# A top-k key feed-forward stage: sums moved off VectorE, residual added in PSUM, wider weighing, another order of work

### What is the reference?

```python
def _layernorm(x, axis=-1, eps=1e-05):
    m = jnp.mean(x, axis=axis, keepdims=True)
    v = jnp.var(x, axis=axis, keepdims=True)
    return (x - m) / jnp.sqrt(v + eps)
...
    q = (x @ Wq + bq).reshape(-1, N_HEADS, D_KEYS)
    q1, q2 = (q[..., :HALF], q[..., HALF:])
    s1 = jnp.einsum('bhc,hnc->bhn', q1, keys[:, 0])
    s2 = jnp.einsum('bhc,hnc->bhn', q2, keys[:, 1])
    s1t, i1 = lax.top_k(s1, TOP_K)
    s2t, i2 = lax.top_k(s2, TOP_K)
    all_scores = (s1t[..., :, None] + s2t[..., None, :]).reshape(-1, N_HEADS, TOP_K * TOP_K)
    all_idx = (i1[..., :, None] * N_KEYS + i2[..., None, :]).reshape(-1, N_HEADS, TOP_K * TOP_K)
    scores, best = lax.top_k(all_scores, TOP_K)
    indices = jnp.take_along_axis(all_idx, best, axis=-1)
    w_d = w_down[indices]
    w_u = w_up[indices]
    inner = jnp.einsum('bd,bhkd->bhk', x, w_d)
    vals = jax.nn.relu(inner) * jax.nn.softmax(scores, axis=-1)
    out = jnp.einsum('bhk,bhkd->bd', vals, w_u)
...
h = h + _L0_ffn_ref(_layernorm(h, axis=-1), L0_ffn_Wq, L0_ffn_bq, L0_ffn_keys, L0_ffn_w_down, L0_ffn_w_up)
```

### What does the change do?

The sums of the layer norm are taken by ScalarE (an identity and a square, each with an accumulator), one step earlier than before; GpSimd turns them into mean and deviation. The sum of the softmax, its reciprocal (as a power of -1) and the product are GpSimd's, in front of its split of the weights into three bf16 parts. The residual rows are multiplied with the identity by TensorE into the same PSUM tile as the projection, and ScalarE copies the tile out. One `weigh` instruction takes both halves of the tokens (1024 elements a partition instead of 512), but for the last unit. The score products are cut into 256 columns. The lists of TensorE, ScalarE and VectorE are put in another order: one-hot groups 0 and 1 directly follow one another, the search for key numbers is in two halves, and the ranks are not interleaved with weighing any more.

```diff
@@ -1368,8 +1370,12 @@
                 if k:
                     upto(pe, s_taken, fr, k)
                 c, f = k // 2, k % 2
-                nc.tensor.matmul(WK[:], zT[:, par, c * TP:c * TP + TP], wc[:, 512 * f:512 * f + 512], start=True, stop=False)
-                nc.tensor.matmul(WK[:], ones[:], bias[:, 512 * f:512 * f + 512], start=False, stop=True).then_inc(s_ready.sem, 1)
+                for q in range(2):
+                    nc.tensor.matmul(WK[:, 256 * q:256 * q + 256], zT[:, par, c * TP:c * TP + TP],
+                                     wc[:, 512 * f + 256 * q:512 * f + 256 * q + 256], start=True, stop=False)
+                    mm = nc.tensor.matmul(WK[:, 256 * q:256 * q + 256], ones[:],
+                                          bias[:, 512 * f + 256 * q:512 * f + 256 * q + 256], start=False, stop=True)
+                mm.then_inc(s_ready.sem, 1)
...
@@ -1412,11 +1418,13 @@
                     upto(pe, aa_taken[0], n, aa_taken[0].per)
                     upto(pe, half_weighed, n, 1)
                     upto(pe, added, n, 0)
+                    pe.wait_ge(hr_loaded[par], 16 * (n // 2 + 1))
                 else:
                     upto(pe, aa_taken[1], n, aa_taken[1].per)
+                nc.tensor.matmul(OT[:, c * DIM:c * DIM + DIM], ident[:], hr[:, par, c, :], start=True, stop=False)
                 for k in range(NP):
                     mm = nc.tensor.matmul(OT[:, c * DIM:c * DIM + DIM], act_in[:, par, k, c * TP:c * TP + TP], wu[:, k, :],
-                                          start=(k == 0), stop=(k == NP - 1))
+                                          start=False, stop=(k == NP - 1))
                 if c == 1:
                     mm.then_inc(out_ready.sem, 1)
...
@@ -1431,17 +1439,38 @@
                     project(n - 1, 1 - par, 0)
                 turn_cols(n, n + 1 if has1 else n)
                 if behind:
-                    inner(n, par, range(INNER[-2], INNER[-1]))
                     project(n - 1, 1 - par, 1)
-                for u in range(UNITS):
-                    weights(n, u)
-                    if has2:
-                        if u == 1:
-                            turn_z(n + 2)
-                        elif 2 <= u < 6:
-                            scores(n + 2, par, u - 2)
-                    if has1 and u >= 2:
-                        inner(n + 1, 1 - par, range(INNER[u - 2], INNER[u - 1]))
+                    inner(n, par, range(15, 16))
+                weights(n, 0)
+                weights(n, 1)
+                if has2:
+                    turn_z(n + 2)
+                if has1:
+                    inner(n + 1, 1 - par, range(0, 4))
+                weights(n, 2)
+                weights(n, 3)
+                if has2:
+                    scores(n + 2, par, 0)
+                if has1:
+                    inner(n + 1, 1 - par, range(4, 5))
+                if has2:
+                    scores(n + 2, par, 1)
+                if has1:
+                    inner(n + 1, 1 - par, range(5, 6))
+                if has2:
+                    scores(n + 2, par, 2)
+                if has1:
+                    inner(n + 1, 1 - par, range(6, 7))
+                if has2:
+                    scores(n + 2, par, 3)
+                weights(n, 4)
+                weights(n, 5)
+                if has1:
+                    inner(n + 1, 1 - par, range(7, 14))
+                weights(n, 6)
+                weights(n, 7)
+                if has1:
+                    inner(n + 1, 1 - par, range(14, 15))
...
@@ -1455,6 +1484,27 @@
                                               bias=shift[:, c:c + 1])
                 zz.then_inc(z_done.sem, 1)
 
+            def add_rows(fr, par):
+                if fr:
+                    upto(act, nmean_done, fr - 1, 1)
+                for c in range(2):
+                    last = nc.scalar.activation(junk[:, c], hx[:, par, c, :], ACT.Identity, accum_out=sums[:, c:c + 1])
+                last.then_inc(sums_done.sem, 1)
+
+            def add_squares(fr, par):
+                upto(act, nmean_done, fr, 1)
+                if fr:
+                    upto(act, veps_done, fr - 1, 1)
+                act.sem_inc(spare, 1)
+                for c in range(2):
+                    last = nc.scalar.activation(junk[:, 2 + c], hx[:, par, c, :], ACT.Square, bias=nmean[:, c:c + 1],
+                                                accum_out=squares[:, c:c + 1])
+                last.then_inc(squares_done.sem, 1)
+
+            def copy_out(n, par):
+                upto(act, out_ready, n, 1)
+                nc.scalar.copy(hr[:, par].rearrange("p c d -> p (c d)"), OT[:, 0:2 * DIM]).then_inc(added.sem, 1)
...
             for n, pair, par, has1, has2, behind in steps(act):
                 copy_cols(n, par)
+                if has2:
+                    normalise(n + 2, par)
+                if n + 3 < NS:
+                    act.wait_ge(hx_loaded[1 - par], 16 * ((n + 3) // 2 + 1))
+                    add_rows(n + 3, 1 - par)
+                    add_squares(n + 3, 1 - par)
                 if behind:
-                    relu(n, par, range(INNER[-2], INNER[-1]))
+                    copy_out(n - 1, 1 - par)
+                    relu(n, par, range(15, 16))
                 if has2:
-                    act.wait_ge(hx_loaded[par], pair * 16 + 32)
-                    normalise(n + 2, par)
                     copy_z(n + 2, par)
...
+                if has1:
+                    key_numbers(n + 1)
+                    exps(n + 1)
+                    relu(n + 1, 1 - par, range(7, 15))
+            copy_out(NS - 1, (NS - 1) % 2)
...
@@ -1534,17 +1603,6 @@
             def then(ins, fr):
                 mark(ins)
                 met(fr)
-
-            def statistics(fr, par):
-                upto(dve, mv_done, fr, 0)
-                for c in range(2):
-                    V.bn_stats(stats[:, c, :], hx[:, par, c, :]).then_inc(stats_done.sem, 1)
-                upto(dve, stats_done, fr, 2)
-                upto(dve, shift_done, fr, 0)
-                dve.sem_inc(spare, 1)
-                for c in range(2):
-                    agg = V.bn_aggr(mv[:, c, :], stats[:, c, :])
-                agg.then_inc(mv_done.sem, 1)
...
@@ -1604,24 +1664,13 @@
             def add_up(fr):
                 met(fr)
                 mark(V.tensor_tensor(half[:, 0:4], pick[:, 0:4], pick[:, 4:8], ALU.add))
-                upto(dve, exp_done, fr, 1)
-                V.tensor_reduce(esum[:, 0, :], ex[:, 1], axis=AX.X, op=ALU.add).then_inc(dve_step.sem, 1)
-                n_step[0] += 1
-                upto(dve, dve_step, fr, n_step[0] - 1)
+                met(fr)
                 mark(V.tensor_tensor(half[:, 4:6], half[:, 0:2], half[:, 2:4], ALU.add))
-                upto(dve, dve_step, fr, n_step[0] - 1)
-                V.reciprocal(esum[:, 1, :], esum[:, 0, :]).then_inc(dve_step.sem, 1)
-                n_step[0] += 1
-                upto(dve, dve_step, fr, n_step[0] - 1)
+                met(fr)
                 mark(V.tensor_tensor(got[:].rearrange("p d r -> p (d r)"), half[:, 4], half[:, 5], ALU.add))
 
             def places(fr):
 
-                upto(dve, dve_step, fr, n_step[0] - 1)
-                V.tensor_tensor(wcol[:].rearrange("p (c k h) -> p c h k", c=2, k=TK),
-                                ex[:, 1].rearrange("p (c h) k -> p c h k", c=2),
-                                esum[:, 1, :].rearrange("p (c h o) -> p c h o", c=2, o=1).to_broadcast([TP, 2, HEADS, TK]),
-                                ALU.mult).then_inc(weights_done.sem, 1)
...
@@ -1657,31 +1706,23 @@
                                 iota[:].rearrange("p (o n) l -> p o n l", o=1).to_broadcast([128, TG // TL, 128, TL]),
                                 ALU.is_equal).then_inc(hot_done.sem, 1)
 
-            def weigh(n, par, u, some=(0, 1)):
+            def weigh(n, par, u, lo=0, hi=2):
                 slot, t0 = u % 2, u * UNIT
                 if u == 0:
                     upto(dve, inner_taken, n, NP // 2)
                 upto(dve, aa_ready[slot], n, u // 2 + 1)
-                for c in some:
-                    sl = act_in[:, par, :, c * TP + t0:c * TP + t0 + UNIT]
-                    last = V.tensor_tensor(sl, sl, AA[slot][c][:].rearrange("p (t n) -> p n t", n=NP), ALU.mult)
-                if c == 1:
+                sl = act_in[:, par].rearrange("p n (c t) -> p n c t", c=2)[:, :, lo:hi, t0:t0 + UNIT]
+                last = V.tensor_tensor(sl, sl, AA[slot][:, lo:hi, :].rearrange("p c (t n) -> p n c t", n=NP), ALU.mult)
+                if hi == 2:
                     last.then_inc(aa_taken[slot].sem, 1)
-                elif u == UNITS - 1:
+                else:
                     last.then_inc(half_weighed.sem, 1)
 
-            def add_back(n, par):
-                upto(dve, out_ready, n, 1)
-                hp = hr[:, par].rearrange("p c d -> p (c d)")
-                V.tensor_tensor(hp, hp, OT[:, 0:2 * DIM], ALU.add).then_inc(added.sem, 1)
...
```

(161 more changed lines are left out.)

33 lines of the change are left out of this document (15 added, 18 removed).

### What does the profiler show before the change?

How to read it: one execution, slowest core, us unless ns; L and a number is a source line. 1 busy time by engine, 2 the same in 40 slices (tenths; PEclk the granted TensorE clock), 3 DMA queues, 4 the chain that set the end, 5 groups by cost and what they waited for, 6 DMA issues and landing times. The chain is left out here.

```text
span 7831.7 us, 210914 instructions
## 1 busy us (share of the span) xinstructions
PE 6593.8 (84%) x81726; PEld 5036.9 (64%) x81726; DVE 6650.3 (85%) x24235; ACT 3258.4 (42%) x6997; POOL 1886.3 (24%) x2655
## 2 busy tenths in 40 slices
PE   8798899889999989547777777678898898899898
PEld 8566666666666666335555555457777777777777
DVE  1688877887777778689999999879999999999998
ACT  0355555555555555335555555422222222222221
POOL 0222222222222222234444444410110110111010
PEclk9799998998998999768888888879999999999898
DMA  7434343343333444000000000000000000000000
GB/s 209 51 52 61 55 56 52 58 59 56 52 52 52 54 57 58 14 4 5 5 5 5 5 5 5 18 23 11 11 9 11 11 9 11 11 9 11 11 9 9
DMA packets 335660, 245.52 MB, mean 31 GB/s; under 512 B 36150, under 2 KB 333401, under 8 KB 334332
## 3 DMA queue, kind: packets, MB, share of 16 engines
q1 hardware_dynamic: 334716, 232.82, 18.2%
HBM read 61.50 MB, written 13.04 MB: 10 GB/s over the span
## 5 line engine op out<-in xcount | busy, mean ns | idle before, releaser
L580 DVE TENSOR_REDUCE negmax<-S 99x4 f32<-99x788 f32 x1024 | 997.6, 974 | 412.0 <-PE S L344 408.9
L467 ACT ACTIVATE probs<-ST 99x792 f32<-99x792 f32 x1024 | 850.4, 830 | 713.3 <-PE ST L354 701.5
L1393 PE MATMUL f_IN<-f_zT,f_wd 128*128 128x256 f32 x3200 | 827.5, 406 | 0.6 <-ACT f_act L1470 0.6
L1405 PE MATMUL f_AA<-f_hotp,f_hot 64*128 64x32 bf16 x38400 | 549.6, 175 | 281.9 <-DVE f_act L1667 234.7
L1405 PEld LDWEIGHTS f_AA<-f_hotp,f_hot 64*128 64x128 bf16 x38400 | 513.1, 94 | 383.1 <-issue 365.7
L344 PE MATMUL S<-ks,qs 96*99 96x198 bf16 x4096 | 597.2, 272 | 188.6 <-DMA ks<-parts 134.4
L1418 PEld LDWEIGHTS f_OT<-f_wu,f_act 128*128 128x128 f32 x6400 | 732.4, 192 | 6.0 <-issue 0.9
L1418 PE MATMUL f_OT<-f_wu,f_act 128*128 128x128 f32 x6400 | 732.9, 275 | 0.8 <-issue 0.8
L344 PEld LDWEIGHTS S<-ks,qs 96*99 96x99 bf16 x4096 | 409.4, 136 | 447.6 <-DVE negmax L580 160.9
L1393 PEld LDWEIGHTS f_IN<-f_zT,f_wd 128*128 128x128 f32 x3200 | 596.0, 198 | 147.5 <-issue 50.8
L879 PE MATMUL a_SC<-a_kT,a_qm 128*128 128x198 f32 (+1 forms) x1716 | 501.0, 458 | 197.9 <-ACT a_kT L957 173.9
(11 more groups left out here) (185 smaller groups left out, 12874.3 us busy)
## 6 DMA issues: line engine op xcount, KB each, us to landing
qs<-parts SPq DMA_DIRECT2D x768, 99.0 KB, 3.9
ks<-parts SPq DMA_DIRECT2D x768, 99.0 KB, 4.6
xbuf<-x_in SPq DMA_DIRECT2D x64, 588.0 KB, 4.5
f_hx<-tokens SPq DMA_DIRECT2D x50, 128.0 KB, 3.2
f_hr<-tokens SPq DMA_DIRECT2D x50, 128.0 KB, 3.2
out<-f_hr SPq DMA_DIRECT2D x50, 128.0 KB, 1.8
qs<-mrows SPq DMA_DIRECT2D x256, 9.3 KB
tokens<-h SPq DMA_DIRECT2D x64, 49.5 KB
```

The lines of the kernel that those rows point to most:

```text
L467: A.activation(probs[:, p].rearrange("p h k w -> p h (k w)"), ST[:, :, 0:2 * W], ACT.Exp, scale=float(HD) ** -0.5).then_inc(st_taken, 1)
L580: V.tensor_reduce(negmax[:, j, :, 2 * p:2 * p + 2].rearrange("p q h -> p h q"), S[:, :, 0:2 * W].rearrange("p h (q k) -> p h q k", q=2)[:, ...
L1393: mm = nc.tensor.matmul(IN[k % 2][:, m * STEP:m * STEP + STEP], wd[:, 2 * k + m, :], zT[:, par, :], start=True, stop=True)
L1405: mm = nc.tensor.matmul(AA[slot][c][:, t * NP:t * NP + NP], hot[64 * c:64 * c + 64, g % 2, tt // TL, :, tt % TL], hotp[64 * c:64 * c + 64, ...
```

### How fast was the old version?

| | |
|---|---|
| the profiled execution | span 7831.7 us (executions without the profiler: 7790.76 to 7829.71) |
| whole kernel, busy | TensorE 6593.8 us (84%), VectorE 6650.3 us (85%), ScalarE 3258.4 us (42%), GpSimd 1886.3 us (24%) |
| VectorE, mean of one, 6500 to 7700 us | layer-norm statistics (L1541) 275 ns x2 a step, aggregates (L1546) 166 ns x2, softmax sum (L1608) 277 ns, reciprocal (L1613) 244 ns, softmax weights (L1621) 383 ns, residual (L1676) 414 ns, weighing (L1667) 681 ns x16, wide one-hot (L1656) 2284 ns x4 |
| GpSimd, mean of one, same stretch | a subtraction of 128x128 (L1757) 454 ns, a cast of 128x128 (L1755) 290 ns, pow of 128x2 (L1746) 720 ns |
| ScalarE, mean of one, same stretch | 128x128 activation (L1454) 483 ns, 128x256 copy out of PSUM (L1460) 372 ns |

### What did the forecast say?

VectorE's list was taken to bound the feed-forward step: 50.8 us of work falls to some 49, a step of about 49.4 us. Saving 4.0 us 49 times, about 195 us, gives 7620 us, range 7560 to 7705.

### Did it help?

Change in run time: +2.4%.

The changed kernel takes 8003.56 us (median of 4 runs, 7977.46 to 8006.0) against 7807.23 us for the kernel before beside it (7790.76 to 7829.71, 4 runs). The ratio is 1.0237 with a 95% interval of 1.02 to 1.0274: slower by about 196 us, where 7620 us were forecast.

A forecast was written before the change was run, and what follows sets the result against it.

The forecast's parts named there:

- So VectorE's list sets the new step.: Feed-forward stage: VectorE's list, about 50.8 us of work a step, falls to some 49 us and bounds a 49.4 us step.
- The forecast's own terms: VectorE's savings a step: statistics and aggregates 0.7, softmax work 0.7, residual 0.33, merged weighing 0.5, ranks giving back 0.4 us.
- statistics, residual and wide weighing: VectorE's list: statistics and aggregates save 0.7 us a step, the residual 0.33, seven merged weighing pairs perhaps 0.5.
- Sum, reciprocal and softmax product: VectorE's list: these softmax instructions leave it, saving 0.7 us a step.
- The ranks: VectorE's list: no longer interleaved with weighing, they give back about 0.4 us a step.
- TensorE's list takes about 46 us, and the residual adds about 0.5.: TensorE's step without the 5.25 us stand and some 2 us of slower running: about 46 us, plus 0.5 for the residual.
- The wait for one-hot group 3: TensorE waits about 2 us a step for this group from VectorE, off the limit.
- The rival with GpSimd and VectorE side by side: GpSimd's work beside the last one-hot group slows both: group 3 doubled, 54 us a step, 7850 us; slower had chance 0.04.

### Why was the prediction wrong?

**The main cause.** The change adds more to TensorE's list than it takes off its waits for VectorE: it cuts the score products in two and puts the weighing units in pairs, and inside a pair TensorE stands until instructions have been loaded. In each of the 50 steps TensorE's work (the time from the start of one group of instructions to the next, without idle time) rose from 48.0 to 51.5 us and its stands (idle time for which the profile names no releaser) from 0.6 to 3.3 us, while its waits for VectorE fell only from 4.6 to 2.3: 53.25 becomes 57.03 us, 189 us in 50 steps. Kernels with one part of the change each divide the 196 us. The moved sums, the residual on TensorE and the wide weighing alone, in the old order, took 7827 us against 7806: about +20 us. Cutting the score products into 256 columns on top of that took 7925 us: +98 us. The new order on top of both gives the 8003.56 us: +78 us. Taken the other way round, whole score products gave the changed kernel 90 us back. So two things of about equal size are the loss: the score pieces and the new order.

**What in the new order costs.** It puts the weighing units (96 matmuls each) in pairs, 192 small matmuls and as many weight loads without anything slower between them. Pairing the units in the kernel before, and nothing else, cost 126 us (7936.87 against 7810.8 us) and raised the stands from 0.62 to 2.87 us a step; setting them apart in the changed kernel removed every stand at a weighing unit and gave 72 us. Between 5300 and 7700 us of the changed kernel 109 of 111 distances from one stand to the next are within 2 of a multiple of 127 matmuls (most often 126, 253 to 255, 507 and 762), so the stands lie on a fixed grid of the instruction stream, not at a place of the program. A matmul and its weight load are two instructions. The page of the profile shows the stream being loaded while the kernel runs:

```profile
q8 instruction: 613, 10.04, 0.6%
```

10.04 MB in 613 packets are 16.4 KB each. The Trainium skill, "Runtime: NRT & Kernel Launch", section "Instruction fetch mechanics", says that instructions are refilled in 16 KiB blocks of 256. By that rule a block ends every 128 matmuls with their loads, and the trace nearly agrees: between 5300 and 7700 us this queue moved 329 packets for 41814 matmuls, one for 127. Its single packets, as the trace records them, tie the stands to it. In the step shown two packets land at 7055.72 and 7071.14 us, and the two stands end at 7057.12 and 7072.47 us. All 103 stands at weighing units end 1.2 to 1.6 us after such a landing, and so do all 274 in the six other kernels that have any. The same section of the Trainium skill calls the cost of crossing a block mostly hidden; here it is not hidden inside a pair, where 75 of 103 stands last 1 to 2.2 us, and the measurement decides.

Which crossings stand is shown only in part. Before 75 of the 103 stands the last 127 matmuls, nearly all of them weighing work, had passed in under 2 us (192 take 2.57 us), so a block used up quickly is the usual case; before 28 they had taken longer. How long the slower work between two units takes matters too: with the units apart it took 1.6 us or more everywhere, and there were no stands. In the variant with the scores whole and one-hot group 3 early as well, it took 1.1 us between the last two units, 127 matmuls passed in 2.9 us, and 17 short stands of 0.17 to 0.88 us were left. The new order gives back part of the loss, since it shortens TensorE's waits for VectorE from 3.9 to 2.3 us a step.

**"So VectorE's list sets the new step."** This step failed. VectorE's work was forecast at about 49 us a step and measured 49.9 (from 50.8 before, both between 6000 and 7000 us), but its waits rose from 2.2 to 6.7 us. So the saving was only 0.9 us, and it went into waiting. The forecast's own terms add up to 2.6 us, which would be 48.2 us of work and not 49. Of these terms statistics, residual and wide weighing came out about as stated (0.64, 0.33 and 0.53 us). Sum, reciprocal and softmax product left the list with 0.59 us, but they had stood between three small additions that each need the one before: these take 1.97 us a step by themselves and took 1.23 with the others between. The ranks did not get 0.4 us shorter either; their first two instructions went from 0.56 to 0.81 us.

**"TensorE's list takes about 46 us, and the residual adds about 0.5."** This term was mis-sized, and the loss lies here. It assumed that the full clock would return with the removed wait, that the pairs would run at the pace of single units, and it left out the score pieces. Measured are 51.5 us of work and 3.3 us of stands. The pieces cost 1.8 us a step, since each brings its own bias matmul (two of 0.21 us for one of 0.31) and the two take longer than the whole (0.63 us a piece, 1.06 for the whole); where the clock is low they cost more. The residual costs 0.64. The low clock stays, since several shorter stands took the place of one long wait: the granted clock went from 0.92 to 0.90 in the stretch from 7000 to 7500 us. The inner products, unchanged in number, went from 15.8 to 17.6 us a step; 0.65 us of that went away with whole score products, 1.0 with the units apart.

**What held.** Splitting the search for key numbers does remove the stand of about 5 us before the third weighing unit. The wait for one-hot group 3, forecast at 2 us, measured 1.9 a step (2.3 for all groups). It wasn't off the limit, as the forecast had it, since TensorE had no slack to give.

**The rival with GpSimd and VectorE side by side.** It didn't happen in that form. The wide one-hot instruction took 2284 ns before and 2296 ns after (with the units apart 2342, a quarter of them 2.5 us). It was GpSimd that slowed down: the power of 128x2 went from 720 to 1691 ns and the product behind it from 195 to 1102 ns. That lay in its slack: in the changed kernel no wait of TensorE or VectorE is put down to GpSimd. In the old order (7827 us for the moved work alone) the power took 720 ns again, so that run says nothing on the slow one; the variant with group 3 early has it at 722 ns too and is still at 7906 us.

**What stays open.** Removing the causes doesn't add up in the new order. Units apart and scores whole together took 7929 us, no better than the units apart alone (7932); TensorE's waits for one-hot groups grew from 2.3 to 5.6 us a step. One of the four runs took 7851 us, and why isn't known. Building group 3 earlier then cut the wait for it from 3.5 to 0.6 us a step, and waits at other places took over (7906 us). So in these variants neither engine's list alone is the limit. Whether some order of both lists would bring VectorE's saving to the end wasn't found. Why a block crossing stands in some slower stretches and not in others isn't shown.

### What carries over to other kernels?

When two engines wait for each other in turn, price the whole list of both, cuts of matmuls included, before calling one of them the limit; an engine's own saving is worth nothing where it then waits. Before putting bursts of very short instructions next to one another, look in the trace for stands without a releaser and count the instructions between them: a regular distance points at instruction supply, and slower work in between may be cheaper (1.6 us or more of it between two units left no stands here, 1.1 us left short ones). Small instructions that depend on each other don't get cheaper when the work between them is moved away. A search that is moved or split shifts its wait; follow it once round the loop.

### What did the runs show of the hardware?

- TensorE stood 2.5 times a step (103 times in 42 steps), for 1.25 us in the mean, on a grid of about 127 matmuls with their weight loads, when these came in pairs of weighing units at 13 ns a matmul. Each stand ended 1.2 to 1.6 us after a 16.4 KB packet of the instruction queue had landed. The changed kernel with all units apart had none at a weighing unit in 43 steps; with one-hot group 3 early as well and the scores whole it had 17, of 0.45 us in the mean.
- A stand of only 1.26 us was followed, some 2.4 us later, by a stretch at half pace (four inner matmuls 1.97 us instead of 1.03) with a granted clock of 0.50, the lower level of 1.2 GHz. In the moved work in the old order, a score product in pieces soon after the wait of 4.6 us took 2.94 us, from start to start, against 1.68 us at the full clock.
- An f32 matmul of 256 columns that follows a bf16 bias matmul takes 0.32 us (0.63 for two); in a row with its like it takes 0.24 us (6.58 us for 28 in undisturbed steps of the same kernel).
- GpSimd's power of 128x2 took 0.72 us, and up to 2.65 us where VectorE's wide one-hot instruction ran beside it; the product behind it took 1102 ns in the mean instead of 195. Beside these two VectorE's instruction kept its 2.28 us. Beside GpSimd's casts and subtractions of 128x128 it took 2.5 us, which happened to one of four wide one-hot instructions with the units apart (43 of 172) and to 5 of 169 in the changed kernel.
